# Second 3x3 stage of a four-layer convolution kernel: power, tables, mix and evacuation at other places in the engines' orders, and the byte clamp on VectorE

## What was changed

In the loop over the 64 tiles of the second 3x3 stage: GpSimd's power for a pair comes one step earlier (lag 4 at even steps, before it was lag 5 at odd ones), and VectorE's tables come two steps later (lag 6 for 4), for which gsums and gra have two buffers. On ScalarE the normalising has lag 7 for 6 and the evacuation of the mix lag 9 for 7; on TensorE the mix has lag 7 for 6 and stands behind the group matmul; on SyncE the store of the mix has lag 13 for 9 and that of the upper half lag 11 for 8. The clamp of the bytes to 15 goes from GpSimd to the head of VectorE's step, with one operation (min) for two. In the first 3x3 stage ScalarE's evacuation of every fourth bank has lag 3 for 2.

```diff
...
-        gsums = sb("gsums", [P, BS_, 3])
-        gsq, gmsq, gve, gra = (sb(n, [P, BS_]) for n in ("gsq", "gmsq", "gve", "gra"))
+        gsums = sb("gsums", [P, 2, BS_, 3])
+        gra = sb("gra", [P, 2, BS_])
+        gsq, gmsq, gve = (sb(n, [P, BS_]) for n in ("gsq", "gmsq", "gve"))
...
@@ sync @@
-                q = t - 9
+                q = t - 13
                 if live(q, NT) and j % 2 == 0:
...
                         sp.dma_start(xm_ob[:, bass.ds((q - 1 + h) * TS_, TS_), :], xms[h * PD:(h + 1) * PD, r]).then_inc(xm_st[r], 16)
-                q = t - 8
+                q = t - 11
                 if live(q, NT):
                     sp.wait_ge(s["s_g1"], 2 * q + 2)
...
@@ gpsimd, second 3x3 stage @@
                     k = j % 4
-                    pool.wait_ge(s["s_u2"], t + 1)
-                    wait(pool, s["s_conv2"], t - 3)
-                    settled(pool)
-                    pool.tensor_scalar(hbf[:, k], hu8[:, k], QA, 0.0, ALU.min, ALU.max).then_inc(s["s_h2"], 1)
                     pool.wait_ge(xin_ld[k], 16 * used_before(i, j, U2, 0, 4) + 16)
...
-                if j % 2 and live(t - 5, NT):
-                    b = i * 4 + (j - 5) // 2
+                if j % 2 == 0 and live(t - 4, NT):
+                    b = i * 4 + (j - 4) // 2
                     pool.wait_ge(s["s_grc"], 4 * b + 4)
-                    wait(pool, s["s_coef"], 2 * b)
+                    wait(pool, s["s_coef"], 2 * (b - 1))
                     settled(pool)
-                    pool.tensor_tensor(gra[:], gve[:], neghalf[:, 0:BS_], ALU.pow).then_inc(s["s_pow"], 1)
+                    pool.tensor_tensor(gra[:, (j - 4) // 2 % 2], gve[:], neghalf[:, 0:BS_], ALU.pow).then_inc(s["s_pow"], 1)
@@ scalar, first 3x3 stage @@
-                q = t - 2
-                if live(q, NT) and j == 2:
+                q = t - 3
+                if live(q, NT) and j == 3:
                     act.wait_ge(s["s_conv1"], q + 1)
...
@@ scalar, second 3x3 stage @@
-                q, r = t - 6, (j - 6) % 4
+                q, r = t - 7, (j - 7) % 4
                 if live(q, NT):
-                    act.wait_ge(s["s_coef"], 2 * (i * 4 + (j - 6) // 2) + 2)
+                    act.wait_ge(s["s_coef"], 2 * (i * 4 + (j - 7) // 2) + 2)
...
-                q = t - 7
+                q = t - 9
                 if live(q, NT) and j % 2 == 0:
-                    b, r = i * 4 + (j - 7) // 2, (j - 7) // 2 % 2
+                    b, r = i * 4 + (j - 9) // 2, (j - 9) // 2 % 2
                     act.wait_ge(s["s_mix"], b + 1)
...
@@ tensor, second 3x3 stage: the mix behind the group matmul @@
-                q = t - 6
-                if live(q, NT):
-                    odd, b, r = j % 2, i * 4 + (j - 6) // 2, (j - 6) // 2 % 2
-                    pe.wait_ge(s["s_g1"], 2 * q + 2)
...
                 if j % 2 == 0 and live(t - 2, NT):
                     b = i * 4 + (j - 2) // 2
                     pe.wait_ge(s["s_st"], b + 1)
...
+                q = t - 7
+                if live(q, NT):
+                    odd, b, r = (j - 7) % 2, i * 4 + (j - 7) // 2, (j - 7) // 2 % 2
+                    pe.wait_ge(s["s_g1"], 2 * q + 2)
...
@@ vector, second 3x3 stage @@
                 if live(t, NT):
+                    dve.wait_ge(s["s_u2"], t + 1)
+                    wait(dve, s["s_conv2"], t - 3)
+                    V.tensor_scalar(hbf[:, j % 4], hu8[:, j % 4], QA, None, ALU.min).then_inc(s["s_h2"], 1)
                     if j % 4 == 0:
...
-                if j % 2 == 0 and live(t - 4, NT):
-                    b = b0_ + (j - 4) // 2
+                if j % 2 == 0 and live(t - 6, NT):
+                    b, r = b0_ + (j - 6) // 2, (j - 6) // 2 % 2
                     dve.wait_ge(s["s_pow"], b + 1)
-                    V.scalar_tensor_tensor(shift[:, bass.ds(b * BS_, BS_)], gsums[:, :, 1], -0.5, gra[:], ALU.mult, ALU.mult).then_inc(s["s_coef"], 1)
-                    V.tensor_scalar(scale_[:, bass.ds(b * BS_, BS_)], gra[:], upper, None, ALU.add).then_inc(s["s_coef"], 1)
+                    V.scalar_tensor_tensor(shift[:, bass.ds(b * BS_, BS_)], gsums[:, r, :, 1], -0.5, gra[:, r], ALU.mult, ALU.mult).then_inc(s["s_coef"], 1)
+                    V.tensor_scalar(scale_[:, bass.ds(b * BS_, BS_)], gra[:, r], upper, None, ALU.add).then_inc(s["s_coef"], 1)
...
                     dve.wait_ge(s["s_grp"], b + 1)
-                    wait(dve, s["s_coef"], 2 * b)
+                    wait(dve, s["s_coef"], 2 * (b - 1))
...
```

More of the change, by code:

```diff
@@ L306, in step @@
                     sp.dma_start(x1_dram[0:PD, bass.ds(q * TS_, TS_), :], x1[0:PD, (j - 4) % 8]).then_inc(x1_st[(j - 4) % 8], 16)
-                q = t - 9
+                q = t - 13
                 if live(q, NT) and j % 2 == 0:
-                    r = (j - 9) // 2 % 2
-                    sp.wait_ge(s["s_mixev"], i * 4 + (j - 9) // 2 + 1)
+                    r = (j - 13) // 2 % 2
+                    sp.wait_ge(s["s_mixev"], i * 4 + (j - 13) // 2 + 1)
                     for h in range(2):
                         sp.dma_start(xm_ob[:, bass.ds((q - 1 + h) * TS_, TS_), :], xms[h * PD:(h + 1) * PD, r]).then_inc(xm_st[r], 16)
-                q = t - 8
+                q = t - 11
                 if live(q, NT):
                     sp.wait_ge(s["s_g1"], 2 * q + 2)
-                    sp.dma_start(x1_dram[PD:P, bass.ds(q * TS_, TS_), :], normed[PD:P, (j - 8) % 4]).then_inc(xh_st[(j - 8) % 4], 16)
+                    sp.dma_start(x1_dram[PD:P, bass.ds(q * TS_, TS_), :], normed[PD:P, (j - 11) % 4]).then_inc(xh_st[(j - 11) % 4], 16)
                 if isinstance(t, int) and t == NT:
@@ L321, in step @@
                     sp.dma_start(gminus, d["gneg"]).then_inc(s["s_gld"], 16)
-            pipeline(sp, NT, U2, 16, 9, step)
+            pipeline(sp, NT, U2, 16, 13, step)
         @block.gpsimd
@@ L395, in step @@
                                            ALU.mult, ALU.add).then_inc(s["s_xr"], 1)
-                if j % 2 and live(t - 5, NT):
-                    b = i * 4 + (j - 5) // 2
+                if j % 2 == 0 and live(t - 4, NT):
+                    b = i * 4 + (j - 4) // 2
                     pool.wait_ge(s["s_grc"], 4 * b + 4)
-                    wait(pool, s["s_coef"], 2 * b)
+                    wait(pool, s["s_coef"], 2 * (b - 1))
                     settled(pool)
-                    pool.tensor_tensor(gra[:], gve[:], neghalf[:, 0:BS_], ALU.pow).then_inc(s["s_pow"], 1)
-            pipeline(pool, NT, U2, 16, 5, step)
+                    pool.tensor_tensor(gra[:, (j - 4) // 2 % 2], gve[:], neghalf[:, 0:BS_], ALU.pow).then_inc(s["s_pow"], 1)
+            pipeline(pool, NT, U2, 16, 4, step)
         @block.scalar
@@ L445, in step @@
                                          ACT.Copy).then_inc(s["s_keep"][0], 1)
-            pipeline(act, NT, 4, 8, 2, step)
+            pipeline(act, NT, 4, 8, 3, step)
             act.wait_ge(s["s_coef2"], 1)
@@ L460, in step @@
                                          bias=col[:, 8:9], scale=col[:, 7:8]).then_inc(s["s_u2"], 1)
-                q, r = t - 6, (j - 6) % 4
+                q, r = t - 7, (j - 7) % 4
                 if live(q, NT):
-                    act.wait_ge(s["s_coef"], 2 * (i * 4 + (j - 6) // 2) + 2)
+                    act.wait_ge(s["s_coef"], 2 * (i * 4 + (j - 7) // 2) + 2)
                     if live(q - 4, NT):
-                        act.wait_ge(s["s_mix"], i * 4 + (j - 10) // 2 + 1)
-                        act.wait_ge(xh_st[r], 16 * used_before(i, j, U2, 6, 4))
+                        act.wait_ge(s["s_mix"], i * 4 + (j - 11) // 2 + 1)
+                        act.wait_ge(xh_st[r], 16 * used_before(i, j, U2, 7, 4))
                     settled(act)
                     for b in range(TS_):
-                        nc.scalar.activation(normed[:, r, b, :], x1[:, (j - 6) % 8, b, :], ACT.Identity,
+                        nc.scalar.activation(normed[:, r, b, :], x1[:, (j - 7) % 8, b, :], ACT.Identity,
                                              bias=shift[:, bass.ds(q * TS_ + b, 1)],
                                              scale=scale_[:, bass.ds(q * TS_ + b, 1)]).then_inc(s["s_g1"], 1)
-                q = t - 7
+                q = t - 9
                 if live(q, NT) and j % 2 == 0:
-                    b, r = i * 4 + (j - 7) // 2, (j - 7) // 2 % 2
+                    b, r = i * 4 + (j - 9) // 2, (j - 9) // 2 % 2
                     act.wait_ge(s["s_mix"], b + 1)
-                    wait(act, xm_st[r], 32 * (i * 2 + (j - 7) // 4))
+                    wait(act, xm_st[r], 32 * (i * 2 + (j - 9) // 4))
                     nc.scalar.activation(xms[:, r].rearrange("p a b -> p (a b)"), bank[:, 4 + r, :], ACT.Copy).then_inc(s["s_mixev"], 1)
-            pipeline(act, NT, U2, 16, 7, step)
+            pipeline(act, NT, U2, 16, 9, step)
             act.wait_ge(s["s_hid"], 1)
@@ L557, in step @@
                                      start=True, stop=True).then_inc(s["s_grp"], 1)
```

(25 more changed lines are left out.)

## What the kernel has to compute

```python
def _gn(v, G=32, eps=1e-5):            # groups of 4 channels, per image
    g = v.reshape(B_, G, C_ // G, H_, W_)
    return ((g - mean(g)) / sqrt(var(g) + eps)).reshape(v.shape)

# layer 0: x is (128 images, 128 channels, 16, 16)
h   = act_quant(bn(_gn(x), gamma1, beta1))      # clip to 0..1, 15 levels
out = conv3x3(h, wq1)
out = act_quant(bn(out, gamma2, beta2))
out = conv3x3(out, wq2)                         # the stage of the change
x   = x + out + _gn(x)

# layer 1
g   = _gn(x)                                    # statistics and tables: also this stage
x1, x2 = g[:, :64], g[:, 64:]
x1  = einsum('bchw,oc->bohw', x1, lk_channel)   # "mix", also this stage
x1  = depthwise 13x13 conv(x1, lk_spatial + kernel made from mean(g[:, :64]))
x   = x + concat(x1, x2)

# layer 2: attention over the 256 pixels, sigmoid gate; layer 3: quantised 3x3 conv
```

## The kernel as it stood

| what | us |
|---|---|
| time, median of 3 runs | 1775.12 (1773.78 to 1776.25) |
| the profiled execution: own time, span | 1774.27, 1772.4 |
| TensorE (PE) busy | 1469.4 (83%) |
| VectorE (DVE) busy | 1340.0 (76%) |
| ScalarE (ACT) busy | 1132.0 (64%) |
| GpSimd (POOL) busy | 577.6 (33%) |

### Its profile

One profiled execution on the slowest core, in us unless ns is written; L12 is line 12 of the kernel. 1 busy time (PEld: TensorE's weight loads), 2 busy tenths in 40 slices (PEclk: granted clock), 3 DMA queues, 4 the chain that ended last, 5 costly groups with the idle time before them and its releaser, 6 DMA issues.

```text
span 1772.4 us, 32521 instructions
## 1 busy us (share of the span) xinstructions
PE 1469.4 (83%) x9230; PEld 1116.8 (63%) x9230; DVE 1340.0 (76%) x2939; ACT 1132.0 (64%) x2443; POOL 577.6 (33%) x668
## 2 busy tenths in 40 slices
PE   0287565556569994899999999999999999999994
PEld 0132222222249882688888888888888888888883
DVE  6787543344449992589899898898998988989985
ACT  5486334333357662677777777777777777777763
POOL 4244534443412310223323333333333333333321
PEclk9998878787879996899999999999999999999997
DMA  9400444444556772101311212213113122131122
GB/s 310 129 0 9 141 129 121 124 130 119 150 202 167 185 171 48 47 27 37 72 36 36 70 36 52 54 36 71 36 36 71 36 44 62 36 71 36 36 48 36
DMA packets 113330, 144.09 MB, mean 81 GB/s; under 512 B 8817, under 2 KB 99441, under 8 KB 112002
## 3 DMA queue, kind: packets, MB, share of 16 engines
q1 hardware_dynamic: 88066, 118.34, 20.8%
q0 software_dynamic: 25216, 25.17, 10.4%
HBM read 76.37 MB, written 67.11 MB: 81 GB/s over the span
## 4 chain that ended last, share of the span: by engine, by line
PE 36%; DVE 25%; issue 12%; POOL 6%; ACT 6%; DMA 2%; DVEq 1%; POOLq 0%; ACTq 0%; SPq 0%
PE bank L1164 10%; PE bank L1230 4%; PE bank L1210 3%; DVE X L926 3%; POOL whi L996 3%; PE bank L500 3%; ACT X L1037 3%; PE bank L548 2%; PE bank L1179 2%; DVE X L1378 2%; PE bank L810 2%; DVE X L1362 2%; DVE X L1350 2%; PE bank L1189 2%; PE bank L1193 2%
## 5 line engine op out<-in xcount | busy, mean ns | idle before, releaser
L1164 PE MATMUL bank<-X 128*128 128x240 f16 (+1 forms) x5184 | 619.0, 273 | 4.2 <-ACT X L1027 3.5
L1164 PEld LDWEIGHTS bank<-X 128*128 128x128 f16 x5184 | 508.7, 99 | 77.3 <-issue 3.7
L1002 POOL TENSOR_TENSOR X<-X 128x512 f16<-128x512 f32 x96 | 139.8, 1471 | 305.5 <-ACT X L1027 305.5
L500 PE MATMUL bank<-hbf,whi 128*128 128x480 bf16 (+2 forms) x640 | 191.0, 443 | 30.4 <-POOL hbf L375 18.7
L1037 ACT ACTIVATE X<-bank,X 128x256 f32<-128x256 f32 x256 | 117.7, 471 | 93.1 <-DVE X L1290 93.1
L500 PEld LDWEIGHTS bank<-hbf,whi 128*128 128x128 bf16 x640 | 70.4, 117 | 149.1 <-issue 88.3
L1290 DVE TENSOR_REDUCE X<-bank 128x2 f32<-128x512 f32 x128 | 85.4, 684 | 62.1 <-PE bank L1210 62.1
L723 DVE SCALAR_TENSOR_TENSOR tab<-gsums,gra 128x4 f32 (+1 forms) x32 | 14.7, 459 | 148.9 <-POOL gra L401 148.9
L1230 PE MATMUL bank<-X 128*128 128x256 f32 x512 | 125.0, 388 | 1.0 <-ACT X L1053 1.0
L469 ACT ACTIVATE wbuf<-x,tab 128x256 f32<-128x256 f32 x128 | 69.3, 590 | 86.9 <-DVE tab L724 81.4
L1045 ACT ACTIVATE X<-X 128x256 f32<-128x256 f32 x256 | 109.2, 505 | 19.6 <-DVE X L1297 19.6
(11 more groups left out here) (225 smaller groups left out, 3243.7 us busy)
## 6 DMA issues: line engine op xcount, KB each, us to landing
X<-in_x SPq DMA_DIRECT2D x32, 512.0 KB, 8.9
xin<-in_x SPq DMA_DIRECT2D x64, 256.0 KB, 2.7
xin<-x_scratch SPq DMA_DIRECT2D x32, 512.0 KB, 5.0
out<-x SPq DMA_DIRECT2D x32, 512.0 KB, 4.2
out<-wbuf POOLq DMA_DIRECT2D x32, 512.0 KB, 6.2
X<-in_band SPq DMA_DIRECT2D x8, 1536.0 KB, 9.7
x_scratch<-x SPq DMA_DIRECT2D x64, 128.0 KB, 2.5
x_scratch<-wbuf SPq DMA_DIRECT2D x64, 128.0 KB, 2.3
```

The lines of the kernel that those rows point to most:

```text
L500: ins = nc.tensor.matmul(o[:, :, yo, xo], w[:, n, tap, :], r[:, :, yi, xi], start=opens, stop=closes and tap == which[-1], skip_group_chec ...
L1002: pool.tensor_tensor(vlo[:, r, n].rearrange("p k e x -> p (k e x)"), vf[:, n].rearrange("p k e x -> p (k e x)"), vhi[:, r, n].rearrange("p ...
L1164: ins = nc.tensor.matmul(o[:, :, xo], w[:, 3 * g + tap, m, :], v[:, r, pair, :, e, xi], start=(part == 0 and tap == 1 and e == 0), stop=(p ...
```

## On the chip

New time over old: 0.9211, so faster.

| | us |
|---|---|
| time before | 1774.45 (1772.86 to 1776.25, 4 runs) |
| time after | 1634.68 (1632.44 to 1636.47, 4 runs) |
| ratio, 95% interval | 0.9211 (0.9195 to 0.9227) |
| span of the profiled execution | 1633.5 (before 1772.4) |

The kernel is 139.8 us faster. It was forecast 1690, with a range of 1662 to 1722; the time lies under it.

A forecast was written before the change was run, and what follows sets the result against it. The prediction took a ring of waits through all engines in the second 3x3 stage, no single engine, to bound the kernel. From 1775 us it took 94 off and added 8 for the drain: 1689, predicted as 1690, range 1662 to 1722.

The forecast's parts named there:

- The ring as the bound, and its opening as the gain: Second 3x3 stage: a chain through all engines returns to the power after 10.38 us a pair; the change cuts it.
- The clamp's move as one of the cuts: Second 3x3 stage: the clamp no longer sits behind GpSimd's power; VectorE gets two clamps a pair, estimated 0.6 us each.
- VectorE as what bounds the stage then, at 6.7 us a pair: Second 3x3 stage after the change: 4.25 us busy, minus 0.4, plus 1.2 of clamps and about 1.6 of waits.
- The waits between dependent small operations: VectorE in the second 3x3 stage: about 1.6 us a pair, added to its busy time.
- About 3.4 us a tile: Second 3x3 stage's hbf writes: 3.4 us a tile for 4.90, over 63 steps 94 us less.
- a second ring, through statistics, group matmul, mix and convolution: Second 3x3 stage after the change: a chain also passing x1 and returning to statistics, put at 7 us.
- TensorE's work at 6.0 us a pair at the old clock: Second 3x3 stage: TensorE's work a pair at the clock before the change, said to fit beside VectorE's 6.7 us.
- The drain: End of the second 3x3 stage: longer lags leave more normalised halves to store behind the next stage's loads; 8 us charged.
- The way to a slower kernel: Second 3x3 stage: VectorE's clamp before x1 joins a ring closing through ScalarE, 10.8 us a pair, about 1790 us; slower 0.05.

## Afterwards

### Why the kernel became 140 us faster, and why the forecast of 85 was too small

The main cause is the new order of the second 3x3 stage, worth 126.6 of the 139.8 us: it opens a ring of waits that ran through all engines once per pair of tiles. In the kernel before, VectorE's table write waited for a power that GpSimd issued only behind the next tile's clamp; the clamp waited for ScalarE's bytes, and those stood behind an evacuation that waited for TensorE's mix. VectorE stood 92.7 of 200 us at that write, and ScalarE 76.0 at that evacuation. In the kernel after both waits are 0.0 in 140 us, and the stage's 64 tiles take 182.1 us for 308.7. With the new order but the clamp left on GpSimd the kernel took 1635.0 us against 1634.7, so the order does it without the clamp. A second cause is the edit in the first 3x3 stage: alone it took the kernel from 1774.5 to 1759.3 us.

What holds such a ring is each engine's own order. In the first stage of the kernel before, ScalarE stood 9.6 us of 55 before an evacuation, and the activations behind it never waited for anything of their own (0.0 us); with that evacuation one step later the kernel gained 15.2 us. The Trainium skill, "PSUM — Partial Sum Buffer", section "Engine vs sequencer instructions", says that the queues of ScalarE, VectorE and GpSimd are strictly first in, first out. The trace agrees.

How the parts add up, by the span of the 64 writes of the clamped tile (hbf) in the second stage:

| power and tables | mix, evacuation, stores | clamp on | span, us | kernel, us |
|---|---|---|---|---|
| old | old | GpSimd | 308.7 | 1774.5 |
| old | old | VectorE | 217.5 | 1682.4 |
| old | late | GpSimd | 253.8 | 1704.7 |
| old | late | VectorE | 225.7 | 1679.1 |
| new | late | GpSimd | 181.2 | 1635.0 |
| new | late | VectorE | 182.1 | 1634.7 |

(The four rows with late mix also have the first stage's edit, worth 15.2 us of the kernel's time but nothing of the span.) "Late" in the second column means late mix behind the group matmul, late normalising, evacuation and stores. With the clamp on GpSimd these take 54.9 us off, and the new power and tables another 72.6. The parts do not add: the clamp alone takes off 91.2, but after the others nothing, and with the clamp on VectorE and the old power the late parts even lengthen the span by 8.2 us, from 217.5 to 225.7; why is open. New power and tables without the late mix were not tried, nor was the place of the group matmul by itself.

Point by point:

- **The ring as the bound, and its opening as the gain: right.** The forecast named the links and the two waits, 92.7 us of 200 before the table write and 82.8 before the group matmul. They are 0.0 and 15.5 us of 140 now.
- **The clamp's move as one of the cuts: right as a mechanism, idle here.** Alone, on the kernel before, it is worth 92 us. The forecast did not see that the orders make it needless.
- **VectorE as what bounds the stage then, at 6.7 us a pair: wrong.** This is the step that failed. A pair takes 5.8 us (182.1 us over 63 steps of a tile, two to a pair), and VectorE waits in it: 25.9 us of 140 before the clamp, 23.7 of them for ScalarE's bytes. With the clamps taken off VectorE again, 0.86 us of its work a pair, the kernel took the same 1635.0 us. The terms were too large as well. VectorE's work is 4.5 us a pair (37.66 us in 8.3 pairs), not 5.05; 0.34 of that is the clamp, 0.86 us for two and not the 1.2 of the forecast. The waits between dependent small operations, put at 1.6 us without a row, are about 0.4: VectorE was busy 104.3 of 140 us, and outside the wait before the clamp it was idle 9.8 us in 23 pairs.
- **"About 3.4 us a tile", which rests on that step, was the term most mis-sized: 2.89 measured.** This is 32 of the missing 54 us (126.6 for 94). The forecast also put a second ring, through statistics, group matmul, mix and convolution, at 7 us, and kept TensorE's work at 6.0 us a pair at the old clock. A pair of 5.8 us leaves room for neither. From 200 us on the granted clock was 1.00, 2.4 GHz, for 0.78 before, and the mix matmuls took 614 ns on average for 775; TensorE's own work is 4.8 us a pair (40.03 us in 8.3 pairs, at 16 instructions a pair).
- **The first stage's edit was left out of the sum.** Alone it is worth 15.2 us (1759.3 us, ratio 0.9894 to 0.9928).
- **The drain was charged 8 us; it costs 4.1.** The mechanism was right: normalising waited 13.5 us there for stores that stand behind the next stage's loads. With the 32 us and the 15.2 us above, the 3.9 us too much here make 51 of the missing 54.
- **The way to a slower kernel** (the ring closes through ScalarE at 10.8 us a pair) did not come about: a pair takes 5.8 us.

On the clock: the granted clock was 0.78 in the old stage, with TensorE busy 59% of the time, and 1.00 in the new one, with 80%; in the new stage's first 45 us it was 0.90. The Trainium skill, "TensorE: Matmul & The Clock Gate", section "What's actually happening", says that the throttled clock is the default and activity releases it. By that rule the old stage's gaps cost twice, and the traces agree in direction. No run here held the clock while it closed the gaps, so how much of the 32 us is the clock's stays open.

What bounds the stage now is open as well. The chain of waits in the kernel after ran mostly along SyncE's queue, but with 6 transfers a pair for 8, the bytes the same, the kernel took 1630.3 us for 1634.7, with overlapping intervals. TensorE is busy 80% and VectorE 75% there. ScalarE waits 28.3 of 140 us for the stores that free its ring of four normalised tiles, and the landings of these stores are 11.7% of the chain of waits from 200 to 335 us, and 21.4% with the fewer transfers. That a ring through these stores is what bounds the stage was not tested: a longer ring of normalised tiles was not tried.

### What to carry to other kernels

When no engine is full, read the chain of waits from one occurrence of an instruction to the next and list the links that are only an engine's order; each can be cut by a later lag and a second buffer. Test cuts one by one and together, because they overlap: here a move worth 92 us alone was worth nothing after the others. Before you name an engine as the next bound, list what it will still wait for: here VectorE stood 25.9 of 140 us before its clamp. Size the gain by the engines' pace in the open state, not in the stalled one, and put every edited place in the sum, also one outside the stage that the change is named after.

### What the runs showed of the hardware

- The clamp of 128x512 bytes to bf16 took 0.43 us on VectorE (one operation) and 0.61 us on GpSimd (two). The Trainium skill, "VectorE: DVE Perf Modes", section "What auto-detection actually checks", says that an operation with a single source, source and destination in SBUF and a suitable shape, can take a 2x mode. The row agrees in direction: 0.43 us against 0.69 for an operation on two sources of the same 512 columns, one of them in PSUM.
- A chain of waits that runs along one queue, here for 12 us without a break, is no proof that the queue is the bound: a quarter of its transfers taken out, the bytes the same, moved the time by 0.3%, with overlapping intervals.
